# Two fifths of the weighing moved from VectorE to GpSimd in a three-layer graph attention

**Profile.** How to read it: one execution, slowest core, us unless ns; L and a number is a source line. 1 busy time by engine, 2 the same in 40 slices (tenths; PEclk the granted TensorE clock), 3 DMA queues, 4 the chain that set the end, 5 groups by cost and what they waited for, 6 DMA issues and landing times. The chain is left out here.

```text
span 2554.7 us, 41535 instructions
## 1 busy us (share of the span) xinstructions
PE 1586.9 (62%) x10225; PEld 1022.3 (40%) x10280; DVE 2181.8 (85%) x5618; ACT 1046.7 (41%) x1562; POOL 930.7 (36%) x952
## 2 busy tenths in 40 slices
PE   2048788776896945555555545566665777746675
PEld 2036666655552333333333334343342333323332
DVE  4879888776788499898999984998988999989997
ACT  2013333222201233333333322766664666746664
POOL 3767777777221077777777700000000000000000
PEclk8558778555655856565556665787877788868878
DMA  5312222221000422223222324555453444444431
GB/s 144 91 28 49 46 47 47 44 43 35 1 0 19 187 78 78 78 77 103 77 78 77 102 86 141 187 189 182 159 186 120 154 142 141 129 141 154 141 103 51
DMA packets 126755, 251.31 MB, mean 98 GB/s; under 512 B 66066, under 2 KB 83411, under 8 KB 123739
## 3 DMA queue, kind: packets, MB, share of 16 engines
q1 hardware_dynamic: 98395, 220.10, 25.8%
q0 software_dynamic: 28160, 28.89, 5.8%
HBM read 165.87 MB, written 83.01 MB: 97 GB/s over the span
## 5 line engine op out<-in xcount | busy, mean ns | idle before, releaser
L1517 DVE TENSOR_SCALAR arena<-iota_bf,arena 128x128 bf16<-128x128 bf16 x2200 | 384.1, 291 | 32.2 <-PE PS L2039 30.5
L2145 PE MATMUL PS<-arena,node_h 128*65 128x320 f32 x1000 | 336.3, 500 | 90.7 <-DVE arena L1680 90.6
L997 ACT ACTIVATE arena<-arena,node_cols 128x640 f32<-128x640 f32 x375 | 300.2, 827 | 199.2 <-DVE arena L1665 199.2
L737 POOL DMA_INDIRECT late<-rel_rows,idx_ring x260 | 261.7, 1006 | 175.6 <-DMA rel_rows<-arena 96.6
L1665 DVE SCALAR_TENSOR_TENSOR arena<-arena,node_cols 128x640 f32<-128x640 f32 x375 | 304.7, 880 | 7.6 <-ACT arena L971 3.9
L737 POOL DMA_INDIRECT late<-src_rows,idx_ring x260 | 257.8, 991 | 90.5 <-issue 78.4
L2035 PE MATMUL PS<-zero_pairs,ident_bf 128*128 128x384 bf16 (+1 forms) x276 | 114.9, 535 | 234.8 <-issue 142.1
L2145 PEld LDWEIGHTS PS<-arena,node_h 128*65 128x65 f32 x1000 | 156.5, 161 | 258.4 <-DVE arena L1680 102.6
L1680 DVE TENSOR_TENSOR arena<-arena 128x3200 f32<-128x3200 f32 x72 | 251.1, 3487 | 0.2 <-issue 0.2
L2145 PE MATMUL PS<-arena,late 128*65 128x320 f32 x500 | 177.3, 522 | 65.8 <-DVE arena L1680 65.7
L1006 ACT ACTIVATE arena<-arena 128x3200 f32<-128x3200 f32 x72 | 206.5, 2868 | 1.7
(11 more groups left out here) (307 smaller groups left out, 3257.1 us busy)
## 6 DMA issues: line engine op xcount, KB each, us to landing
arena<-pair_counts SPq DMA_DIRECT2D x75, 800.0 KB, 4.4
arena<-edge_mask SPq DMA_DIRECT2D x50, 800.0 KB, 4.2
pair_counts<-arena SPq DMA_DIRECT2D x22, 1600.0 KB
late<-pair_counts SPq DMA_DIRECT2D x25, 800.0 KB, 7.9
edge_mask<-arena SPq DMA_DIRECT2D x25, 800.0 KB, 6.4
rel_rows<-arena SPq DMA_DIRECT2D x25, 512.0 KB, 2.6
arena<-attr_parts SPq DMA_DIRECT2D x440, 18.0 KB
attr_parts<-arena SPq DMA_DIRECT2D x6, 1248.0 KB, 7.7
```

The lines of the kernel that those rows point to most:

```text
L737: pool.indirect_dma_start(row_slot(k)[:, s * F:(s + 1) * F], None, table, bass.IndirectOffsetOnAxis(ap=idx_ring[:, c:c + 1], axis=0))\
L997: A.activation(w_slot(t), w_slot(t), ACT.Relu, bias=node_col(n, 3)[:, b:b + 1])\
L1517: i = V.tensor_scalar(pair_hot(k, a)[:, s * P:(s + 1) * P], iota_bf[:, 0:P], index[:, ds(g * CSTEP + s, 1)], None, ALU.is_equal)
L2145: i = T.matmul(bank(c % 2 * 2 + half, 0, 320, F + 1), node_hs[n % 2][:, b * (F + 2):b * (F + 2) + F + 1], w_group(m)[:, (b % CHUNK * 2 + h ...
```

**Old kernel.**

- median of 3 runs: 2557.02 us (2549.42 to 2557.9)
- the profiled execution: 2556.55 us, span 2554.7 us
- VectorE (DVE) busy: 2181.8 us, 85%
- TensorE (PE) busy: 1586.9 us, 62%
- ScalarE (ACT) busy: 1046.7 us, 41%
- GpSimd (POOL) busy: 930.7 us, 36%, none of it after about 1,500 us
- VectorE busy between 2,000 and 2,200 us: 99%
- VectorE busy between 1,900 and 2,000, and 2,200 and 2,300 us: 85% and 87%

**Computes.**

```python
def _gat_conv(x, src, dst, W, a_src, a_dst, b, n_nodes):
    h = x @ W
    alpha_s = h @ a_src
    alpha_d = h @ a_dst
    e = alpha_s[src] + alpha_d[dst]
    e = jnp.where(e > 0, e, NEG_SLOPE * e)
    m = jax.ops.segment_max(e, dst, num_segments=n_nodes)
    m = jnp.where(jnp.isfinite(m), m, 0.0)
    ex = jnp.exp(e - m[dst])
    s = jax.ops.segment_sum(ex, dst, num_segments=n_nodes)
    alpha = ex / (s[dst] + 1e-16)
    out = jax.ops.segment_sum(alpha[:, None] * h[src], dst, num_segments=n_nodes)
    return out + b
...
h = jax.nn.relu(_gat_conv(x, src, dst, W1, a1s, a1d, b1, n))
h = jax.nn.relu(_gat_conv(h, src, dst, W2, a2s, a2d, b2, n))
return _gat_conv(h, src, dst, W3, a3s, a3d, b3, n)
```

**Modification.** In layers 1 and 2, in all groups but the last of a layer, VectorE weighs the first three of the five blocks (1,920 columns). ScalarE widens the counts of the other two (1,280 columns) from u16 to fp32, and GpSimd multiplies them in, block by block. Of the two destination rows of a chunk only one is copied to SBUF; TensorE then writes the other to the same PSUM bank, where the shifts read it. The PSUM banks of the small steps move so that they keep clear of that row. Two semaphores are merged into others.

```diff
+        pool_counts = raw_counts[:, PIECE:].bitcast(fp32)
...
+        POOL_BLOCKS = 2
+        BY_DVE = (CHUNK - POOL_BLOCKS) * CHUNK * P
+        def shared(m):
+            return m >= BLOCKS and not last_of_layer(m)
...
+        def low_rows(c):
+            return bank(4 + c % 2 * 2, 0, CHUNK * P)
+        def free_banks(during):
+            n, c = during
+            return 4 if n == 0 or c % 2 else 6
...
+            for m in range(BLOCKS, 3 * BLOCKS):
+                if shared(m):
+                    pool.wait_ge(S("gexp"), pieces_by(m + 1))
+                    pool.wait_ge(S("counts_widened"), shared_before(m) + 1)
+                    for b in range(CHUNK - POOL_BLOCKS, CHUNK):
+                        w = slice(b * CHUNK * P, (b + 1) * CHUNK * P)
+                        pool.tensor_tensor(w_group(m)[:, w], w_group(m)[:, w],
+                                           pool_counts[:, w.start - BY_DVE:w.stop - BY_DVE], ALU.mult)\
+                            .then_inc(S("pool_weighted"), 1)
...
             def copy_dst_rows(n, c):
                 act.wait_ge(S("gdst_psum"), n * CHUNK + c + 1)
+                if n:
+                    A.activation(dst_rows[c % 2][:, 0:CHUNK * P], low_rows(c), ACT.Copy)\
+                        .then_inc(S("gdst_rows"), 1)
+                    return
...
+                        if shared(m):
+                            act.wait_ge(S(f"counts_in{m % SLABS}"), 16 * (m // SLABS + 1))
+                            reached(act, S("pool_weighted"), POOL_BLOCKS * shared_before(m))
+                            A.activation(pool_counts[:, 0:PIECE - BY_DVE],
+                                         slab(count_slabs, m, PIECE)[:, BY_DVE:], ACT.Copy)\
+                                .then_inc(S("counts_widened"), 1)
...
                 if b == 0:
                     dve.wait_ge(S("gdst_rows"), n * CHUNK + c + 1)
+                    if n:
+                        dve.wait_ge(S("low_rows"), (n - 1) * CHUNK + c + 1)
...
-                V.scalar_tensor_tensor(out=w_slot(t), in0=rows[:, CHUNK * P:], scalar=node_col(n, 2)[:, b:b + 1],
+                low = low_rows(c) if n else rows[:, CHUNK * P:]
+                V.scalar_tensor_tensor(out=w_slot(t), in0=low, scalar=node_col(n, 2)[:, b:b + 1],
...
+                    w = slice(0, BY_DVE if shared(m) else PIECE)
                     dve.wait_ge(S("gexp"), pieces_by(m + 1))
-                    V.tensor_tensor(w_group(m), w_group(m), slab(count_slabs, m, PIECE), ALU.mult)\
-                        .then_inc(S("weighted"), 1)
+                    V.tensor_tensor(w_group(m)[:, w], w_group(m)[:, w], slab(count_slabs, m, PIECE)[:, w],
+                                    ALU.mult).then_inc(S("weighted"), 1)
...
             def turn_dst(n, c):
...
+                if n:
+                    rows_from(low_rows(c), chunk_cols[:, CHUNK:2 * CHUNK]).then_inc(S("gdst_psum"), 1)
+                    pe.wait_ge(S("gdst_rows"), n * CHUNK + c + 1)
+                    rows_from(low_rows(c), chunk_cols[:, 2 * CHUNK:3 * CHUNK]).then_inc(S("low_rows"), 1)
...
+                    if shared(m) and b % CHUNK >= CHUNK - POOL_BLOCKS:
+                        pe.wait_ge(S("pool_weighted"), POOL_BLOCKS * shared_before(m) + b % CHUNK - (CHUNK - POOL_BLOCKS) + 1)
```

More of the change, by code:

```diff
@@ L325, in pieces_by, with shared_before, out_bank, h_bank @@
             return m + (CHUNK - 1) * (m // BLOCKS)
+        POOL_BLOCKS = 2
+        BY_DVE = (CHUNK - POOL_BLOCKS) * CHUNK * P
+        def shared(m):
+            return m >= BLOCKS and not last_of_layer(m)
+        def shared_before(m):
+            return sum(map(shared, range(m)))
+        def low_rows(c):
[3 more added lines that the diff above has]
+            return 4 if n == 0 or c % 2 else 6
+        def out_bank(during):
+            return 7 if during[0] == 0 else free_banks(during)
+        def h_bank(during):
+            return 6 if during[0] == 0 else free_banks(during)
         def last_of_layer(m):
@@ L520, in _ @@
                 sp.dma_start(ints_sb[0:TROW, :].rearrange("q (a f) -> q a f", a=4),
-                             sorted_ints.rearrange("a (q f) -> q a f", q=TROW)).then_inc(S("sorted_in"), 16)
+                             sorted_ints.rearrange("a (q f) -> q a f", q=TROW)).then_inc(S("sort_split"), 16)
                 sp.dma_start(attr_half, halves(sorted_attr)[:, 0, :]).then_inc(S("attr_half_in"), 16)
@@ L612, in counts_in @@
                     sp.wait_ge(S("weighted"), pieces_by(m - SLABS + 1))
+                    if shared(m - SLABS):
+                        sp.wait_ge(S("counts_widened"), shared_before(m - SLABS) + 1)
                 sp.dma_start(slab(count_slabs, m, PIECE),
@@ L770, in _ @@
                 pool.memset(part(k, 0)[:, :, F:F + 1], 1.0)
-            pool.memset(small[:, 3:4], 0.0).then_inc(S("count_column"), 1)
+            pool.memset(small[:, 3:4], 0.0).then_inc(S("consts"), 1)
             rest(gathers(0, src_rows, "l0_pre"))
@@ L948, in scale_mask, with copy_XT_chunk, copy_h_chunk, copy_as_row @@
                     .then_inc(S("mask_scaled_a"), 1)
-            def copy_XT_chunk(n, c):
+            def copy_XT_chunk(n, c, during):
                 act.wait_ge(S("xT_psum"), 3 * len(XG) + n * CHUNK + c + 1)
                 A.activation(xt_area[0:F, c % 2 * CHUNK * P:(c % 2 + 1) * CHUNK * P],
-                             bank(4, 0, CHUNK * P, F), ACT.Relu if n else ACT.Copy).then_inc(S("xT"), 1)
-            def copy_h_chunk(n, c):
+                             bank(free_banks(during), 0, CHUNK * P, F), ACT.Relu if n else ACT.Copy)\
+                    .then_inc(S("xT"), 1)
+            def copy_h_chunk(n, c, during):
                 act.wait_ge(S("gh_psum"), n * CHUNK + c + 1)
-                A.activation(blocks_of(node_hs[n % 2], c, F + 2), bank(6, 0, CHUNK * (F + 2)), ACT.Copy)\
+                A.activation(blocks_of(node_hs[n % 2], c, F + 2), bank(h_bank(during), 0, CHUNK * (F + 2)),
+                             ACT.Copy)\
                     .then_inc(S("gh"), 1)
-            def copy_as_row(n, c):
+            def copy_as_row(n, c, during):
                 act.wait_ge(S("gas_psum"), n * CHUNK + c + 1)
-                A.activation(blocks_of(as_rows[n % 2], c, P), bank(4, 0, CHUNK * P), ACT.Copy)\
+                A.activation(blocks_of(as_rows[n % 2], c, P), bank(free_banks(during), 0, CHUNK * P), ACT.Copy)\
                     .then_inc(S("gas_row"), 1)
@@ L984, in _ @@
                 for c in range(CHUNK) if n == 0 else (CHUNK - 1,):
-                    copy_XT_chunk(n, c)
-                    copy_h_chunk(n, c)
+                    copy_XT_chunk(n, c, (n, -1))
+                    copy_h_chunk(n, c, (n, -1))
                     if n == 0:
                         scale_mask(c)
-                    copy_as_row(n, c)
+                    copy_as_row(n, c, (n, -1))
                 copy_dst_rows(n, 0)
@@ L1012, in _ @@
                             if q == 2:
-                                copy_XT_chunk(n + 1, c - 1)
-                                copy_h_chunk(n + 1, c - 1)
+                                copy_XT_chunk(n + 1, c - 1, (n, c))
+                                copy_h_chunk(n + 1, c - 1, (n, c))
                             if q == 3:
-                                copy_as_row(n + 1, c - 1)
+                                copy_as_row(n + 1, c - 1, (n, c))
                 copy_out_T(n, CHUNK - 1)
@@ L1107, in _ @@
                     V.tensor_copy(rank[:, 3:4], rank[:, 2:3]).then_inc(S("sort_free"), 1)
-                dve.wait_ge(S("sorted_in"), 16)
+                dve.wait_ge(S("sort_split"), 32 * TILES + 16)
             dve.sem_inc(S("ordered"), 1)
@@ L1678, in weigh, with divide @@
                 else:
+                    w = slice(0, BY_DVE if shared(m) else PIECE)
                     dve.wait_ge(S("gexp"), pieces_by(m + 1))
-                    V.tensor_tensor(w_group(m), w_group(m), slab(count_slabs, m, PIECE), ALU.mult)\
-                        .then_inc(S("weighted"), 1)
-            def divide(n, c):
+                    V.tensor_tensor(w_group(m)[:, w], w_group(m)[:, w], slab(count_slabs, m, PIECE)[:, w],
+                                    ALU.mult).then_inc(S("weighted"), 1)
+            def divide(n, c, during):
                 dve.wait_ge(S("gout_psum"), n * CHUNK + c + 1)
-                back = bank(7, 0, CHUNK * (F + 1)).rearrange("p (b f) -> p b f", f=F + 1)
+                back = bank(out_bank(during), 0, CHUNK * (F + 1)).rearrange("p (b f) -> p b f", f=F + 1)
                 total = chunk_cols[:, 4 * CHUNK:5 * CHUNK]
@@ L1710, in _ @@
                     largest_head(n, 0)
-                    divide(n - 1, CHUNK - 1)
+                    divide(n - 1, CHUNK - 1, (n - 1, CHUNK))
                     largest_head(n, 1)
@@ L1742, in _ @@
                         if c and q == 1:
-                            divide(n, c - 1)
+                            divide(n, c - 1, (n, c))
```

(51 more changed lines are left out.)

**After the run.** Run time went down by 1.2%.

The changed kernel takes 2525.65 us (2521.68 to 2529.41, four runs) against 2556.89 us: a ratio of 0.9882, 95% interval 0.9864 to 0.99, about 31 us off. The profiled execution took 2526.32 us, its span is 2524.6 us.

A forecast was written before the change was run, and what follows sets the result against it. The prediction took VectorE to set the pace in the two later layers. 53 us off for the weighing, less 4 for last chunks and 6 for chunk starts, gave 43 us off: 2,515 us, range 2,497 to 2,543 us.

The forecast's parts named there:

- GpSimd's products run beside the shifts: Shared groups, layers 1 and 2: two products of 640 columns, about 3.3 us, run beside the next five shifts, 4.4 us.
- The case named as the way to slower: GpSimd's products and VectorE's operations exclude each other from SBUF: 48 groups each 2 us longer, about 2,650 us; slower had 0.06.
- ScalarE's work stays hidden: Groups of the first four chunks: ScalarE's 8.3 us, including 1.3 us of widening, hides under VectorE's 10.1 us.
- the gain of 1.33 us lies on the path in all 40 groups with a maximum, 53 us: VectorE's shorter weighing saves 1.33 us in each of the 40 groups with a maximum: 53 us off.
- a chunk start costs 0.8 us, 6 us in all: At eight chunk starts, rows go transpose, copy, transpose in series behind a shorter weighing: 0.8 us each, 6 us lost.
- the last chunks, where ScalarE takes over the pace, lose 4 us: Each layer's last chunk: VectorE falls from 7.9 to 6.6 us, ScalarE needs 8.3; about eight groups lose 0.5 us each.
- the weighing takes 2.16 us: VectorE's weighing, cut from 3,200 to 1,920 columns at 1.04 ns a column, takes about 2.16 us.

**Why the prediction was right in its direction and too high in its size.**

The kernel became 31 us faster, where 42 us (2,515 us) were forecast within 2,497 to 2,543 us. The main cause is the one named: VectorE, which sets the pace of the two later attention layers, weighs 1,920 columns instead of 3,200. The operation fell from 3.49 to 2.27 us, 48 times, 58.5 us in all. With all but two columns of the widening and of each product left out, so that only the shorter weighing and the row in PSUM remain, the kernel took 2510.88 us. About half of the 58.5 us came through: VectorE's busy time in the two layers fell by 55.2 us, but its idle time rose by 25.2 us, from 26.9 to 52.1.

**That GpSimd's products run beside the shifts: right, and it hangs on the row in PSUM.** With that row alone and no sharing the kernel took 2555.74 us, no change (ratio 0.9984, 0.9968 to 1.0). With the sharing but both rows in SBUF it took 2593.36 us: a shift (a minimum and an addition over 640 columns) then means 1,099 ns instead of 875, as it has to wait for products. The case named as the way to slower, the engines shutting each other out, is real for operations with two inputs in SBUF; the price named for it, 2,650 us, was too high. Two products, put at 3.3 us, take 2.86 us beside the shifts.

The Trainium skill, page "SBUF — State Buffer", section "Who interferes with whom", says that a VectorE instruction with two SBUF inputs contends with a GpSimd instruction that reads SBUF, and that one with at most one SBUF input outside the two-port modes does not. The traces agree for the shifts: 1,099 ns with both inputs in SBUF, 875 ns with one in PSUM.

**That ScalarE's work stays hidden: the step that failed.** The prediction set ScalarE's 8.3 us a group, widening included, against VectorE's 10.1 us. In a plain group this held: it went from 10.8 to 9.44 us, 1.35 us less, as forecast (both sums, 11.4 and 10.1 us, were too high, as neighbouring operations overlap in the trace: five shifts of 881 ns took 4.07 us). But the sum had no term for VectorE's waits for round trips through ScalarE and TensorE (at the division of a finished chunk's sums, and at the features of the next layer), though before the change VectorE already waited 17.8 us for divisions and 3.2 us for the next layer's features in these two layers. There the place of the widening in ScalarE's sequence counts. At the three waits of 3.02 us for the features VectorE came 1.3 us earlier, ScalarE's copy 1.1 us later, and TensorE's product took 2.37 instead of 1.30 us. The waits for the division and the features rose by 20.2 us, from 33.5 to 53.7 us. With the widening left out the kernel took 2510.28 us, and the two layers lost 12.2 us, 11.1 us of it idle time of VectorE. That is the largest part of the missing gain that one run shows, though 5.6 of the 12.2 us lie between the layers and in the last chunks, where ScalarE was forecast to set the pace. Putting ScalarE's small copies for the other engines ahead of the widening brought only 3.8 us there, because the products then met VectorE's copies and weighings.

**That the gain of 1.33 us lies on the path in all 40 groups with a maximum, 53 us: too high.** Those groups stand in the first four chunks of each layer, and these eight chunks gained 28.7 us. What is missing, from the timeline: three waits of 3.02 us for the features of layer 2 (9.1), six of 0.65 to 0.93 us ahead of the division (4.2), four weighings at 3.26 or 3.27 us instead of 2.15 beside products (4.5), 3.8 us more of waits at the chunk starts (for which the prediction had the term judged next), and two groups too many in the count (2.7), as the weighing runs one group late. Together these come to the 24.3 us that are missing.

**That a chunk start costs 0.8 us, 6 us in all, as the two rows now come one after the other: too high.** VectorE's gaps ahead of the first shifts of these eight chunks came to 3.9 us after and next to nothing (0.03 us) before; six of them are 0.39 us.

**That the last chunks, where ScalarE takes over the pace, lose 4 us: right in kind, too high.** ScalarE does set the pace there, the division waits 5.67 us instead of 1.57, and layer 1's last chunk grew from 47.9 to 50.7 us. But layer 2's last chunk and end shrank by 2.2 us: 0.6 us lost in all.

**That the weighing takes 2.16 us: right where nothing disturbs it** (2.15 us). Products beside it raised the mean to 2.27 us, 5.7 us in all. Yet with all but two columns of each product left out the two layers lost only 3.2 us, and that run's 2523.99 us can't be told from the changed kernel's.

So the time fell within a range that was wide enough for parts that were off: the first four chunks were forecast at 47 us net of their chunk starts and gained 28.7, the last chunks cost 0.6 us and not 4, and 1.9 us came from the stretch between the layers, which had no term.

What stays open is the rest. Without widening and products VectorE was busy for 63.8 us less than before the change, and the two layers took 523.1 us, 46.9 us less; VectorE still idled 16.9 us more than before. VectorE's earlier arrival and TensorE's slower product for the features both have a part in it, as the timeline shows for the 3.02 us; no run takes either away alone.

**What to carry to other kernels.**

Taking work from the engine that sets the pace brought its full price here only in the stretches where that engine waited for nobody (1.35 us in a plain group). Where it waited for a round trip, it merely arrived earlier, and the help's own step (a widening of 1.25 us) delayed the trip when it stood ahead of that trip's copies. So list the waits of the engine that sets the pace, and what little slack they have, before summing shares. Before giving GpSimd work beside VectorE, look which of VectorE's operations read two inputs from SBUF, and aim the work at the others: the same sharing gave 2525.65 us with one input of the shifts in PSUM and 2593.36 us with both in SBUF. Moving a helper's step out of one wait needs a look at what its follower then meets.

**What the runs showed of the hardware that was not expected.**

Beside operations of VectorE that read two inputs from SBUF, GpSimd's products and these operations took turns by whole instructions. In the timeline after, at the start of layer 1:

```profile
1975.60 3.48 DVE L1689 CUSTOM_DVE_ANT_0 late<-arena 128x3200 bf16<-128x3200 bf16 x1
...
1976.80 6.65 POOL L822 TENSOR_TENSOR arena<-arena,late 128x640 f32<-128x640 f32 x2 [508.70 <-ACT late L1057]
1979.00 0.08 DVE L1689 DVE_READ_ACCUMULATOR2_ANT seg_max<- 128x1 f32 x1
1979.00 3.27 DVE L1737 TENSOR_TENSOR arena<-arena 128x1920 f32<-128x1920 f32 x1
```

Two products, 1.31 us each at their shortest, took 6.65 us. The times fit only whole turns: the first product (1,976.80 to 1,980.25 us) waits for the end of the maximum, the weighing then waits for it (3.27 instead of 2.15 us, to 1,982.27), and the second product (to 1,983.44) waits for the weighing.

Even a copy of five columns with one SBUF input was held up by a product, 0.93 us instead of 0.17, when ScalarE's small copies were put ahead of the widening and the products came later. The Trainium skill, page "SBUF — State Buffer", section "Who interferes with whom", says that a copy can enter a two-port mode and can then contend, when its operands meet the conditions. The trace agrees that this copy was held up; in which mode it ran no run shows.

The features' product took 2.37 us with the changed kernel, after 3.71 us of idle TensorE, and 1.30 us before the change, after 0.90 us. It ran at either level of TensorE's clock: the eighth column is the share granted, 0.50 (1.2 GHz) after, from 2,044 us on, and 1.00 (2.4 GHz) before, in the last line.

```profile
2042.00:2043.00 1.00, 0.00 (x0) 0.00 (x0) 1.00 (x1) 1.00 (x2) 0.00 (x0) 1.00 0.76 128
2043.00:2044.00 1.00, 0.32 (x2) 0.35 (x2) 0.54 (x1) 0.58 (x1) 0.87 (x1) 0.71 0.79 269
2044.00:2045.00 1.00, 1.00 (x7) 1.00 (x6) 0.00 (x0) 0.00 (x0) 1.00 (x2) 0.50 1.05 410
...
2047.00:2048.00 1.00, 0.75 (x7) 0.78 (x8) 1.00 (x1) 0.15 (x1) 0.00 (x0) 1.00 0.81 115
```

How long TensorE had idled just before does not settle it alone. With the row in PSUM and no sharing the same product took 2.37 us after 2.40 us of idleness; without widening and products it once took 1.30 us after 3.93 us.
